# Sum passes of a four-layer graph network: single-row transfers addressed in bytes, 32 numbers a load, 39 tiles by row instead of 25

## Chip, core and metric

The kernel runs on one core of a Trainium2 chip. The metric is the device time of one execution in microseconds; the runs shown are summed up by their median.

## What is computed

Four graph layers follow each other on 6250 nodes of 128 features and 106250 edges that are sorted by their destination: an attention layer, a softmax (GAT) layer, a GIN layer and a relation layer of two steps. The last three steps each contain a plain sum over edges: a row of a table is fetched for each edge and added into the row of the edge's destination. These sums are what the change touches.

```python
    def _L2_gnn_ref(node_features, edge_index, W1, b1, W2, b2, eta, ln_gamma, ln_beta):
        ...
        src, dst = (edge_index[0], edge_index[1])
        hu = node_features[src]
        sum_hu = jax.ops.segment_sum(hu, dst, num_segments=node_features.shape[0])
        z = (1.0 + eta) * node_features + sum_hu
        ...
        def _rgcn_layer(h, src, dst, et, W, SW, b, activate, residual):
            xw = jnp.einsum('nc,rco->rno', h, W)
            msg = xw[et, src]
            agg = jax.ops.segment_sum(msg, dst, num_segments=N)
            out = h @ SW + agg
```

## The kernel before, in words

The edges are cut into tiles of 128 (831 tiles, padded to 832), one edge on each of the 128 partitions; the nodes are cut into 49 blocks of 128. An item is a pair of a tile and a block that has edges in it: 880 items. Four tiles make a tile unit (208 of them), four items make an item unit (220). The kernel is a row of stages with a barrier between them; each engine's program is written out by hand, and semaphores order the engines against each other.

A sum pass (`sum_items`) runs three times: over `gin_table`, and twice over a `rel_table` of 8 rows for each node. In it

- POOL (GpSimd) runs `gather_tiles`: for each tile one indirect DMA brings 128 rows of 512 bytes into a slot of a ring of 64 slots in on-chip memory. Before it opens a tile unit whose slots were used before, it waits for `summed`, a count of the item units that are done.
- SP goes through the tile units in order: it waits until a unit's gathers have landed, and counts `landed` up by one.
- TensorE, for each item unit, loads four slot numbers and one unit number from `K.numbers` into registers, waits for `landed`, multiplies four membership matrices (128 edges by 128 nodes) with the four gathered tiles, and counts `summed`.
- VectorE builds the membership matrices (`member`, four buffers) and adds the four products to the sums in `K.acc` (`add_sums`).
- Some tiles are not gathered by POOL but "by row": every 32nd tile except the first (T = 32, 64, ... 800: 25 tiles) is brought by 128 single-row DMAs from SP (T = 64, 128, ...: 12 tiles) or ScalarE's queue (T = 32, 96, ...: 13 tiles) into one of four extra slots. ScalarE has nothing else to do in a sum pass. The engine first loads 8 row numbers from `list_by_row` into registers, then issues 8 DMAs (`BURST`), and so on. SP does one such burst behind each `landed` that it counts, for a tile of the next round of 64:

```python
                sp.wait_ge(gathered[n], arrived[n])
                if by_row:
                    rows.after_landed(sp, T)
                sp.sem_inc(landed, 1)
                ...
                    rows.bring(sp, mybir.EngineType.SP, coming, n * BURST)
```

`build_graph` writes the two lists of row numbers (`row_list0`, `row_list1`) to device memory once, near the start of the kernel; each sum pass reads its list back.

Of the kernel before, what the change touches and what calls it, by code (L numbers as in the profile page):

```python
# [4 lines left out]
P = 128  # L5
F32 = mybir.dt.float32
BF16 = mybir.dt.bfloat16
I32 = mybir.dt.int32
ALU = mybir.AluOpType
ACT = mybir.ActivationFunctionType  # L10
AX = mybir.AxisListType

D = 128
# [23 lines left out]
class Step:  # L37


    def __init__(self, i, s, per):  # L40
        self.i, self.s, self.per = i, s, per
# [312 lines left out]
def build_graph(nc, g, K, x, row_lists):  # L354
# [4 lines left out]
    NT = G * P  # L359
    with ExitStack() as ctx:  # L360
        M = Memory(nc, ctx, K, "prep")
        dst_rows, src_rows, type_rows = edge_rows(g, K)
# [10 lines left out]
        spare = K.member[:, :, :, :].rearrange("p a k d -> p (a k d)").bitcast(I32)  # L373
        rel_i, hand, hand_slot = spare[:, 0:NT], spare[:, NT:2 * NT], M.within(K.acc, 5 * NT, [P, NT], I32)
        rel_ready, lists_kept, hand_chain = M.sem("rel_ready"), M.sem("lists_kept"), M.sem("hand_chain")
        consts = M.sem("consts")
# [13 lines left out]
        @block.sync  # L390
        def _(sp):
            load_nodes(sp, 0, NB // 2)
            sp.dma_start(row_lists[0].rearrange("p (g c) -> p g c", c=P), src_rows[:, :, :]).then_inc(lists_kept, 16)
            sp.wait_ge(rel_ready, 1)
            sp.dma_start(row_lists[1], rel_i[:, :]).then_inc(lists_kept, 16)
            sp.wait_ge(lists_kept, 2 * 16)
# [16 lines left out]
        def _(dve):  # L413
# [79 lines left out]
            for a in range(len(arrays)):  # L493
                if a == 1:
                    by_hand()
                dve.wait_ge(table_ready, a + 1)
# [237 lines left out]

def row_slot(T):

    return TILE_RING + T // BY_ROW % ROW_SLOTS


def gather_tiles(nc, pool, K, g, table, index, gathered, summed, opened, by_row=False):  # L740


    slots = TILE_RING // UNIT
    for v in range(g.tile_units):
        if v >= slots:
            last_item = (v - slots) * UNIT + UNIT - 1 + g.blocks - 1
            pool.wait_ge(summed, last_item // UNIT + 1)
        pool.sem_inc(opened, 1)
        for k in range(UNIT):
            at = v * UNIT + k  # L750
            if by_row and at % BY_ROW == 0 and at:
                continue
            slot = row_slot(at) if at % BY_ROW == 0 else at % TILE_RING
            pool.indirect_dma_start(out=K.ring[:, slot, 0:D], out_offset=None, in_=table,  # L754
                                    in_offset=bass.IndirectOffsetOnAxis(ap=index[:, at:at + 1], axis=0),
                                    ).then_inc(gathered[v % slots], 16)
# [10 lines left out]
class ByRow:  # L767


    def __init__(self, nc, g, K, table, list_by_row, rows_in, summed):  # L770
        self.nc, self.g, self.K, self.table, self.list, self.rows_in, self.summed = nc, g, K, table, list_by_row, rows_in, summed

    def after_free(self, eng, T):

        if T >= BY_ROW * (ROW_SLOTS + 1):
            eng.wait_ge(self.summed, (T - BY_ROW * ROW_SLOTS + self.g.blocks - 1) // UNIT + 1)
# [11 lines left out]
    def after_landed(self, eng, T):  # L788

        m = T // BY_ROW  # L790
        eng.wait_ge(self.rows_in[m % ROW_SLOTS], 16 * P * (m // ROW_SLOTS + (m % ROW_SLOTS > 0)))

# [152 lines left out]
def sum_items(nc, g, K, name, table, index, row_list):  # L945

    with ExitStack() as ctx:
        M = Memory(nc, ctx, K, name)
# [4 lines left out]
        opened = M.sem("opened")  # L953
        list_by_row = M.sb("list_by_row", [P, g.groups, P], I32)
        list_in, rows_in = M.sem("list_in"), [M.sem(f"rows_in{b}") for b in range(ROW_SLOTS)]
        rows = ByRow(nc, g, K, table, list_by_row, rows_in, summed)
        tiles = g.tile_units * UNIT
        block = ctx.enter_context(nc.Block())

        @block.gpsimd  # L960
        def _(pool):
            gather_tiles(nc, pool, K, g, table, index, gathered, summed, opened, by_row=True)

        @block.sync
        def _(sp):
            sp.dma_start(list_by_row[:, :, :], row_list.rearrange("p (g c) -> p g c", c=P)).then_inc(list_in, 16)
            sp.wait_ge(list_in, 16)
            arrived, slots = [0] * (TILE_RING // UNIT), TILE_RING // UNIT
            for v in range(g.tile_units):
                T, n = v * UNIT, v % slots  # L970
                by_row = v and T % BY_ROW == 0
                arrived[n] += 16 * (UNIT - 1 if by_row else UNIT)
                sp.wait_ge(gathered[n], arrived[n])
                if by_row:
                    rows.after_landed(sp, T)
                sp.sem_inc(landed, 1)  # L976
                coming = (v // slots + 1) * TILE_RING
                if coming < tiles:
                    if n == 0:
                        rows.after_free(sp, coming)  # L980
                    rows.bring(sp, mybir.EngineType.SP, coming, n * BURST)

        @block.scalar
        def _(act):
            act.wait_ge(list_in, 16)
            for T in range(BY_ROW, tiles, 2 * BY_ROW):
                rows.after_free(act, T)
                for n in range(P // BURST):
                    rows.bring(act, mybir.EngineType.Activation, T, n * BURST)

# [820 lines left out]
class Kept:  # L1811


    def __init__(self, nc, ctx, g):
        def sb(name, shape, dt=F32):
            return ctx.enter_context(nc.sbuf_tensor(name, shape, dt))
# [16 lines left out]
        self.rows = sb("row_numbers", [P, CHUNK_RING * PER_CHUNK, UNIT], I32)  # L1833
        self.ring = sb("ring", [P, CHUNK_RING * CHUNK + ROW_SLOTS, ROW1])
        self.member = sb("member", [P, RING, UNIT, P])
# [71 lines left out]
```

## Time and profile before

| what | before |
|---|---|
| median of 3 runs | 6488.56 us (6488.51 to 6488.71) |
| profiled execution, its own time | 6494.99 us |
| span of that execution's instructions | 6493.2 us |
| busy share of PE, VectorE, ScalarE, POOL | 50%, 52%, 16%, 65% |

The time is that of the whole execution; the span runs from the first to the last profiled instruction. All times of single instructions, waits and stretches come from the one profiled execution and count from the start of its span. Engines are PE (TensorE matmuls), PEld (TensorE weight loads), DVE (VectorE), ACT (ScalarE), POOL (GpSimd) and SP. A "q" behind the name of an engine means its instruction queue: register loads, waits and the issue of DMAs. No engine is busy over the whole span, since the stages have different limits; the three sum passes are read stage by stage.

### The profile page before, as it was taken

How to read it: one execution, taken by the hardware profiler on the slowest of the kernel's cores; microseconds unless marked ns; L12 is line 12 of the kernel's file. 1: busy time of each engine (PE TensorE's matmuls, PEld its weight loads, DVE VectorE, ACT ScalarE, POOL GpSimd, SP SyncE). 2: the span in 40 equal slices, each digit the busy share in tenths (PEclk: the TensorE clock that was granted, in tenths of full speed). 3: DMA queues.
4: the chain of work that ended last, by engine and by line, in shares of the span. 5: the costliest groups of instructions: out<-in, count | busy, mean ns of one | idle time of the engine just before them, and what ended most of it. 6: DMA issues, size and time to landing. Idle time of an engine off the chain costs nothing. (4 is left out here: it accounts for less than half of the span.)

```text
span 6493.2 us, 126912 instructions
## 1 busy us (share of the span) xinstructions
PE 3250.7 (50%) x16357; PEld 2654.2 (41%) x16358; DVE 3390.0 (52%) x10621; ACT 1023.8 (16%) x4116; POOL 4215.0 (65%) x4632
## 2 busy tenths in 40 slices
PE   4666666684444444402444445844444483444441
PEld 3555555543444444401333334433333343333331
DVE  5666666665666666674433334733333343333334
ACT  1111111133444444410000001400000020000000
POOL 3777777525766666525777776477777716777773
PEclk9777777755666565555555556855555585555555
DMA  2111111101211111111111111311111131111111
GB/s 61 49 48 49 48 48 48 34 16 44 56 50 50 50 50 49 44 30 46 54 55 55 54 55 62 145 51 54 55 55 55 53 158 60 55 55 54 55 54 42
DMA packets 228690, 357.21 MB, mean 55 GB/s; under 512 B 107537, under 2 KB 148900, under 8 KB 228212
## 3 DMA queue, kind: packets, MB, share of 16 engines
q0 software_dynamic: 132256, 274.73, 15.2%
q1 hardware_dynamic: 82268, 74.12, 3.3%
q10 hardware_dynamic: 13688, 4.21, 0.3%
q14 instruction: 450, 3.69, 0.2%
q8 instruction: 28, 0.46, 0.0%
HBM read 290.61 MB, written 62.12 MB: 54 GB/s over the span
## 5 line engine op out<-in xcount | busy, mean ns | idle before, releaser
L1011 PE MATMUL bank<-ring,member 128*128 x5280 | 1353.6, 437 | 1950.0 <-SPq L976 1259.9
L940 DVE TENSOR_TENSOR acc<-acc,bank 128x128 f32 x3520 | 1004.9, 285 | 2006.8 <-PE bank L1011 1552.6
L1011 PEld LDWEIGHTS bank<-ring,member 128*128 128x128 f32 x5280 | 1164.6, 325 | 2138.8 <-issue 2138.8
L754 POOL DMA_INDIRECT ring<-rel_table,rel_tile x1614 | 1543.2, 956 | 674.2 <-issue 438.9
L1101 POOL DMA_INDIRECT ring<-soft_table,row_numbers x880 | 849.3, 965 | 393.5 <-issue 265.8
L754 POOL DMA_INDIRECT ring<-in_x,src_tile x832 | 845.2, 1016 | 288.8 <-issue 266.6
L754 POOL DMA_INDIRECT ring<-gin_table,src_tile x807 | 773.0, 958 | 262.8 <-issue 221.8
L1229 PE MATMUL bank<-ring,member 128*128 128x132 f32 x1760 | 428.6, 419 | 611.9 <-ACT member L1167 477.1
L1229 PEld LDWEIGHTS bank<-ring,member 128*128 128x128 f32 x1760 | 377.5, 313 | 632.1 <-issue 533.6
L814 DVE TENSOR_TENSOR member<-col,node 128x512 f32<-128x512 f32 x660 | 455.4, 690 | 39.6 <-issue 39.1
L911 PE MATMUL bank<-own,attn_member_t 128*128 x1760 | 363.9, 371 | 60.0 <-issue 54.5
L911 PEld LDWEIGHTS bank<-own,attn_member_t 128*128 128x128 f32 x1760 | 309.3, 264 | 104.6 <-issue 104.6
L920 PE MATMUL bank<-ring,attn_gated 128*128 x1760 | 347.9, 363 | 7.1 <-DVE attn_gated L887 5.9
L920 PEld LDWEIGHTS bank<-ring,attn_gated 128*128 128x128 f32 x1760 | 325.2, 276 | 20.0 <-issue 13.3
L875 DVE TENSOR_TENSOR attn_product<-bank,ring 128x128 f32<-128x128 f32 x880 | 194.5, 283 | 233.4 <-SPq L764 174.8
L1356 DVE TENSOR_TENSOR acc<-acc,bank 128x132 f32 x880 | 255.7, 291 | 104.4 <-PE bank L1229 5.3
L903 PE MATMUL bank<-ident_b,attn_member_b 128*128 128x128 bf16 x880 | 103.9, 252 | 356.8 <-DVE attn_member_b L814 356.8
L1621 POOL TENSOR_TENSOR ring<-ring,affine 128x128 f32<-128x128 f32 x147 | 66.7, 454 | 280.8 <-DVE ring L1572 237.4
L903 PEld LDWEIGHTS bank<-ident_b,attn_member_b 128*128 128x128 bf16 x880 | 58.5, 108 | 406.5 <-DVE attn_member_b L814 274.7
L856 ACT ACTIVATE attn_gate<-attn_logit 128x4 f32<-128x4 f32 x220 | 45.2, 205 | 1020.5 <-DVE attn_logit L882 1020.5
L1457 ACT ACTIVATE rel_nodes_root<-rel_nodes_moments,eps 128x1 f32<-128x1 f32 x49 | 14.4, 295 | 1114.3 <-DVE rel_nodes_moments L1452 1114.3
L1152 ACT COPY peak<-soft_node_u 128x4 f32 x880 | 170.0, 193 | 105.7 <-ACT peak L1152 13.8
(271 smaller groups left out, 4222.2 us busy)
## 6 DMA issues: line engine op xcount, KB each, us to landing
ring<-rel_table ACTq DMA_DIRECT2D x3328, 0.5 KB
ring<-rel_table SPq DMA_DIRECT2D x3072, 0.5 KB
ring<-gin_table ACTq DMA_DIRECT2D x1664, 0.5 KB
ring<-rel_table,rel_tile POOLq DMA_INDIRECT x1614, 2.5
rel_table<-gin_nodes_rows SPq DMA_DIRECT2D x49, 512.0 KB, 2.6
rel_table<-rel_nodes_rows SPq DMA_DIRECT2D x49, 512.0 KB, 2.6
ring<-gin_table SPq DMA_DIRECT2D x1536, 0.5 KB
ring<-soft_table,row_numbers POOLq DMA_INDIRECT x880
```

The costliest lines, as they stand in the source:

```text
L754: pool.indirect_dma_start(out=K.ring[:, slot, 0:D], out_offset=None, in_=table, in_offset=bass.IndirectOffsetOnAxis(ap=index[:, at:at + 1] ...
L814: return nc.vector.tensor_tensor(K.member[:, u.s % RING, :, :] if out is None else out, bcast(K.col[:, :], 1, UNIT), K.node[:, bass.ds(u.a ...
L875: last = nc.vector.tensor_tensor(product[:, k, :], bank_q[u.s % 2][:, k * P:(k + 1) * P], at_slot(K, slot[k], D), ALU.mult)
L903: last = nc.tensor.transpose(turned_view(u)[:, k, :], member_b[:, u.s, k, :], K.ident_b[:, :])
L911: last = nc.tensor.matmul(bank_q[u.s % 2][:, k * P:(k + 1) * P], member_t[:, u.s % 2, k, :], at_block(K.own, b[k], D), start=True, stop=True)
L920: last = nc.tensor.matmul(bank_s[u.s % 2][:, k * P:(k + 1) * P], gated[:, u.s % 2, k, :], at_slot(K, slot[k], D), start=True, stop=True)
L940: nc.vector.tensor_tensor(into, into, banks[u.s % 2][:, k * P:(k + 1) * P], ALU.add).then_inc(added, 1)
L1011: last = nc.tensor.matmul(banks[u.s % 2][:, k * P:(k + 1) * P], K.member[:, u.s, k, :], at_slot(K, slot[k], D), start=True, stop=True)
L1101: pool.indirect_dma_start(out=K.ring[:, u.s * CHUNK + k, 0:ROW1], out_offset=None, in_=table, in_offset=bass.IndirectOffsetOnAxis(ap=index ...
L1152: nc.scalar.copy(K.peak[:, bass.ds(registers[0][k], 1), :].rearrange("p a h -> p (a h)"), node_u[:, u.s % 2, k, TOPMOST, :]).then_inc(peak ...
L1229: last = nc.tensor.matmul(sum_of(j, k), K.member[:, j, k, :], K.ring[:, u.s * CHUNK + j * UNIT + k, 0:W], start=True, stop=True)
L1356: nc.vector.tensor_tensor(into, into, sum_of(j, k), ALU.add).then_inc(added, 1)
```

## The change

The two lists now hold byte offsets instead of row numbers (VectorE multiplies source number and relation row number by 512 when it writes them). A single-row DMA names 512 one-byte elements that start at the offset in a register, where before it named 128 four-byte elements of a row whose number was in a register. A load now fills 32 registers instead of 8. Every 16th tile from T = 48 on is a candidate; of five candidates in a row SP takes those with T/16 mod 5 equal to 0 or 2 (19 tiles), ScalarE's queue those with 1 or 3 (20 tiles), POOL keeps the fifth (10 tiles). Together 39 tiles are brought by row, in 8 extra slots. SP issues up to 13 rows behind each `landed` that it counts, for a tile whose slot should be free by then.

```diff
-BY_ROW, ROW_SLOTS, BURST = 32, 4, 8
+BY_ROW, ROW_SLOTS, BURST = 16, 8, 32
+BY_SP, BY_ACT, OF, FIRST_BY_ROW, ROWS_PER_UNIT = (0, 2), (1, 3), 5, 48, 13
...
-            nc.vector.tensor_copy(rel_i[:, :], rel_f.rearrange("p g c -> p (g c)")).then_inc(rel_ready, 1)
-
-            def by_hand():
+            for into, rows in zip(row_bytes, (src_f, rel_f)):
+                nc.vector.tensor_scalar(into, rows.rearrange("p g c -> p (g c)"), float(4 * D), None,
+                                        ALU.mult).then_inc(bytes_ready, 1)
...
+def tile_slot(T):
+
+    return T % TILE_RING if T % BY_ROW else TILE_RING + T // BY_ROW % ROW_SLOTS
+
+
+def tiles_by_row(g, turns):
+
+    return [T for T in range(FIRST_BY_ROW, g.tile_units * UNIT, BY_ROW) if T // BY_ROW % OF in turns]
...
+        self.flat, self.last = table.rearrange("n d -> (n d)").bitcast(U8), (table.shape[0] - 1) * 4 * D
...
+    def bring(self, eng, engine, T, r):
+
+        if r == 0 and T >= BY_ROW * ROW_SLOTS:
+            eng.wait_ge(self.summed, (T - BY_ROW * ROW_SLOTS + self.g.blocks - 1) // UNIT + 1)
+        if r % BURST == 0:
+            self.numbers[engine] = self.nc.values_load_multi_w_load_instructions(
+                self.list[T % P:T % P + 1, T // P, r:r + BURST], engines=(engine,), min_val=0, max_val=self.last,
+                skip_runtime_bounds_check_because="edges name nodes of the graph")[1]
+        at = self.numbers[engine][r % BURST]
+        eng.dma_start(self.K.ring[r:r + 1, tile_slot(T), 0:D].bitcast(U8),
+                      self.flat[bass.ds(at, 4 * D)].rearrange("(a d) -> a d", a=1)
+                      ).then_inc(self.rows_in[T // BY_ROW % ROW_SLOTS], 16)
...
+def tell_landed_and_bring(sp, g, gathered, landed, rows, mine):
+
+    slots = TILE_RING // UNIT
+    arrived, waiting = [0] * slots, [(T, r) for T in mine for r in range(P)]
+    for v in range(g.tile_units):
+        T = v * UNIT
+        arrived[v % slots] += 16 * (UNIT - (T in rows.tiles))
+        sp.wait_ge(gathered[v % slots], arrived[v % slots])
+        if T in rows.tiles:
+            rows.after_rows(sp, T)
+        sp.sem_inc(landed, 1)
+        for _ in range(ROWS_PER_UNIT):
+            if waiting and (waiting[0][0] - BY_ROW * ROW_SLOTS + g.blocks) // UNIT + 3 <= v:
+                sp_row = waiting.pop(0)
+                rows.bring(sp, mybir.EngineType.SP, *sp_row)
...
-            if by_row and at % BY_ROW == 0 and at:
+            if at in by_row:
                 continue
...
-    def bring(self, eng, engine, T, first):
-
-        q, r = T // P, T % P
-        numbers = self.nc.values_load_multi_w_load_instructions(
-            self.list[r:r + 1, q, first:first + BURST], engines=(engine,), min_val=0, max_val=self.table.shape[0] - 1,
-            skip_runtime_bounds_check_because="edges name nodes of the graph")[1]
-        for j in range(BURST):
-            eng.dma_start(self.K.ring[first + j:first + j + 1, row_slot(T), 0:D],
-                          self.table[bass.ds(numbers[j], 1), :]).then_inc(self.rows_in[T // BY_ROW % ROW_SLOTS], 16)
...
+        by_sp, by_act = tiles_by_row(g, BY_SP), tiles_by_row(g, BY_ACT)
+        by_row = ByRow(nc, g, K, M, table, by_sp + by_act, summed)
...
+            by_row.load_list(sp, row_list)
+            sp.wait_ge(by_row.list_in, 16)
+            tell_landed_and_bring(sp, g, gathered, landed, by_row, by_sp)
...
+            act.wait_ge(by_row.list_in, 16)
+            for T in by_act:
+                for r in range(P):
+                    by_row.bring(act, mybir.EngineType.Activation, T, r)
```

SP's instructions at the start of the first sum pass, before the change. ISA is one instruction that makes a byte offset out of a row number in a register (the trace calls it FUSED_REGOPS); register moves and bare semaphore waits are not listed here.

```order
171 L966 DMA gin_list_by_row<-row_list 128x896
172 L781 TENSOR_LOAD gin_list_by_row
173 L785 ISA
174 L785 DMA ring<-gin_table 1x128
175 L785 ISA
176 L785 DMA ring<-gin_table 1x128
177 L785 ISA
178 L785 DMA ring<-gin_table 1x128
```

The same place on SP after the change. A wait is shown at the instruction behind it, under the first name that its semaphore had in the program: here each is the landing of one tile unit's gathers, behind which `landed` is counted; the row of the first load carries those of the units 0 to 3.

```order
171 L762 DMA gin_list_by_row<-row_list 128x896
172 L769 TENSOR_LOAD gin_list_by_row [waits attn_logit,fold_zeroed,fold_iotas,fold_loaded,fold_chain]
173 L773 DMA ring<-gin_table 1x512 x13
174 L773 DMA ring<-gin_table 1x512 [waits fold_ident_ready]
175 L773 DMA ring<-gin_table 1x512 x12
176 L773 DMA ring<-gin_table 1x512 [waits fold_turned]
177 L773 DMA ring<-gin_table 1x512 x5
178 L769 TENSOR_LOAD gin_list_by_row
179 L773 DMA ring<-gin_table 1x512 x7
180 L773 DMA ring<-gin_table 1x512 [waits fold_turned_out]
181 L773 DMA ring<-gin_table 1x512 x12
```

The ISA row ahead of each DMA is gone, a load stands ahead of 32 DMAs instead of 8, and 13 DMAs stand between two landings instead of 8; the first ones stand behind unit 3.

ScalarE's queue at the start of the first sum pass, before (the pattern of load, ISA and DMA is SP's) and then after:

```order
1651 L983 UNCONDITIONAL_BRANCH
1652 L781 TENSOR_LOAD gin_list_by_row
1653 L785 ISA
1654 L785 DMA ring<-gin_table 1x128
1655 L785 ISA
1656 L785 DMA ring<-gin_table 1x128
```

```order
1651 L1000 UNCONDITIONAL_BRANCH
1652 L769 TENSOR_LOAD gin_list_by_row
1653 L773 DMA ring<-gin_table 1x512 x32
1654 L769 TENSOR_LOAD gin_list_by_row
1655 L773 DMA ring<-gin_table 1x512 x32
1656 L769 TENSOR_LOAD gin_list_by_row
```

Nothing but loads and single-row DMAs is left on ScalarE's queue. On POOL the pass had 807 gathers and now has 793.

## Rows read from the trace of the kernel before

**Rows 1.** POOL's gathers by pass: ns min/median/max, first and last start; idle before:

```profile
L754 POOL DMA_INDIRECT ring<-gin_table,src_tile x807: 938/944/1456, 2973.7 to 4003.4; - x162
  issue: 221.8, 726
  PE bank L1011: 35.9, 80
...
L754 POOL DMA_INDIRECT ring<-rel_table,rel_tile x807: 938/944/1461, 4191.8 to 5219.1; - x162
...
L754 POOL DMA_INDIRECT ring<-rel_table,rel_tile x807: 938/944/1442, 5366.4 to 6395.2; - x162
```

**Rows 2.** Timeline of POOL in the first pass (start, us, what, idle before):

```profile
3012.84 0.94 POOL L754 DMA_INDIRECT ring<-gin_table,src_tile  x1 [0.30 <-issue]
3014.09 0.94 POOL L754 DMA_INDIRECT ring<-gin_table,src_tile  x1 [0.30 <-issue]
```

**Rows 3.** Timeline of POOL at its longest wait in the first pass:

```profile
3064.27 0.94 POOL L754 DMA_INDIRECT ring<-gin_table,src_tile  x1 [11.79 <-PE bank L1011]
```

**Rows 4.** Timeline of all engines at the end of the first pass:

```profile
4003.45 0.94 POOL L754 DMA_INDIRECT ring<-gin_table,src_tile  x1 [0.30 <-issue]
...
4009.93 1.57 DVE L940 TENSOR_TENSOR acc<-acc,bank 128x128 f32 x4 [4.84 <-PE bank L1011]
```

**Rows 5.** Timeline of PE where it catches up after a wait:

```profile
3044.57 2.07 PE L1011 MATMUL bank<-ring,member 128*128 x8 [26.72 <-SPq L976]
3048.67 2.07 PE L1011 MATMUL bank<-ring,member 128*128 x8 [2.02 <-DVE acc L940]
```

**Rows 6.** SP's landings in the first pass (line L976):

```profile
L976 SPq EVENT_SEMAPHORE  x208: 17/17/24522, 2975.8 to 4007.4; - x104
```

**Rows 7.** Waits of SP in the first pass (us, times, longest):

```profile
SPq L976 <- DMA ring<-gin_table,src_tile: 195.9, 152, 6.7
SPq L976 <- DMA ring<-gin_table: 40.3, 13, 24.6
```

**Rows 8.** Timeline of ScalarE's queue: first 140 DMAs, seven inside a burst:

```profile
2976.49 73.49 ACTq L785 DMA_DIRECT2D ring<-gin_table  x140
...
2981.32 2.54 ACTq L785 DMA_DIRECT2D ring<-gin_table  x7
```

**Rows 9.** Timeline of SP's queue inside a burst (seven DMAs):

```profile
2991.77 2.67 SPq L785 DMA_DIRECT2D ring<-gin_table  x7
```

**Rows 10.** Instructions of the single-row DMAs (line L785, all passes for the first two):

```profile
L785 ACTq FUSED_REGOPS  x4992: 37/37/43, 2976.4 to 6289.5; - x200
L785 SPq FUSED_REGOPS  x4608: 37/37/43, 2980.7 to 6324.1; - x192
...
L785 ACTq DMA_DIRECT2D ring<-gin_table x1664: 228/229/536, 2976.5 to 3898.4; - x185
L785 SPq MOVE ring<-gin_table x1536: 29/29/37, 2980.8 to 3932.2; - x192
L785 SPq DMA_DIRECT2D ring<-gin_table x1536: 224/225/324, 2980.9 to 3932.3; - x192
```

**Rows 11.** Instructions of the node loads (line L387, in a loop over blocks):

```profile
L387 SPq MOVE x_nodes<-in_x x24: 29/29/29, 40.4 to 59.2; - x24
...
L387 SPq DMA_DIRECT2D x_nodes<-in_x x24: 342/342/406, 40.5 to 59.2; - x24
```

**Rows 12.** Loads of 8 list entries into registers (line L781):

```profile
L781 ACTq TENSOR_LOAD <-gin_list_by_row x208: 547/828/967, 2975.8 to 3894.2; - x104
L781 SPq TENSOR_LOAD <-gin_list_by_row x192: 683/688/879, 2980.0 to 3928.5; - x192
```

**Rows 13.** Loads of 4 (L726) and of 16 (L1083) numbers into registers:

```profile
L726 DVEq TENSOR_LOAD <-numbers x880: 338/345/579, 133.9 to 6396.7; - x176
...
L1083 ACTq TENSOR_LOAD <-numbers x55: 1012/1022/1220, 1536.8 to 2761.6; - x55
L1083 DVEq TENSOR_LOAD <-numbers x55: 1096/1101/1115, 1555.4 to 2772.8; - x55
```

More of the change, by code:

```diff
@@ L8 @@
 I32 = mybir.dt.int32
+U8 = mybir.dt.uint8
 ALU = mybir.AluOpType
@@ L373, in build_graph @@
         spare = K.member[:, :, :, :].rearrange("p a k d -> p (a k d)").bitcast(I32)
-        rel_i, hand, hand_slot = spare[:, 0:NT], spare[:, NT:2 * NT], M.within(K.acc, 5 * NT, [P, NT], I32)
-        rel_ready, lists_kept, hand_chain = M.sem("rel_ready"), M.sem("lists_kept"), M.sem("hand_chain")
+        row_bytes = [spare[:, j * NT:(j + 1) * NT] for j in range(2)]
+        hand, hand_slot = item_mod.bitcast(I32), M.within(K.acc, 5 * NT, [P, NT], I32)
+        bytes_ready, lists_kept, hand_chain = M.sem("bytes_ready"), M.sem("lists_kept"), M.sem("hand_chain")
         consts = M.sem("consts")
@@ L392, in _ @@
             load_nodes(sp, 0, NB // 2)
-            sp.dma_start(row_lists[0].rearrange("p (g c) -> p g c", c=P), src_rows[:, :, :]).then_inc(lists_kept, 16)
-            sp.wait_ge(rel_ready, 1)
-            sp.dma_start(row_lists[1], rel_i[:, :]).then_inc(lists_kept, 16)
+            for j in range(2):
+                sp.wait_ge(bytes_ready, j + 1)
+                sp.dma_start(row_lists[j], row_bytes[j]).then_inc(lists_kept, 16)
             sp.wait_ge(lists_kept, 2 * 16)
@@ L475, in _, with by_hand_slots @@
             nc.vector.tensor_copy(K.cut_back[:, :, 1:CHUNK + 1], by_chunk[:, :, ::-1])
[L476 to L478 removed]
+            for into, rows in zip(row_bytes, (src_f, rel_f)):
+                nc.vector.tensor_scalar(into, rows.rearrange("p g c -> p (g c)"), float(4 * D), None,
+                                        ALU.mult).then_inc(bytes_ready, 1)
+            def by_hand_slots():
                 slot, tile = row(K.numbers, SLOT_NO), row(tile_i, SLOT_NO)
@@ L494, in _ @@
                 if a == 1:
-                    by_hand()
+                    by_hand_slots()
                 dve.wait_ge(table_ready, a + 1)
@@ L732, in at_block, with __init__, load_list, after_rows @@
     return t[:, bass.ds(b, 1), start:start + n].rearrange("p a d -> p (a d)")
-def row_slot(T):
-    return TILE_RING + T // BY_ROW % ROW_SLOTS
-def gather_tiles(nc, pool, K, g, table, index, gathered, summed, opened, by_row=False):
+def tile_slot(T):
+    return T % TILE_RING if T % BY_ROW else TILE_RING + T // BY_ROW % ROW_SLOTS
+def tiles_by_row(g, turns):
+    return [T for T in range(FIRST_BY_ROW, g.tile_units * UNIT, BY_ROW) if T // BY_ROW % OF in turns]
+class ByRow:
+    def __init__(self, nc, g, K, M, table, tiles, summed):
+        self.nc, self.g, self.K, self.summed, self.tiles = nc, g, K, summed, tiles
+        self.flat, self.last = table.rearrange("n d -> (n d)").bitcast(U8), (table.shape[0] - 1) * 4 * D
+        self.list = M.sb("list_by_row", [P, g.groups, P], I32)
+        self.list_in, self.rows_in = M.sem("list_in"), [M.sem(f"rows_in{b}") for b in range(ROW_SLOTS)]
+        self.numbers = {}
+    def load_list(self, eng, row_list):
+        eng.dma_start(self.list[:, :, :], row_list.rearrange("p (g c) -> p g c", c=P)).then_inc(self.list_in, 16)
+    def bring(self, eng, engine, T, r):
[9 more added lines that the diff above has]
+                      ).then_inc(self.rows_in[T // BY_ROW % ROW_SLOTS], 16)
+    def after_rows(self, eng, T):
+        brought = sum(t <= T and (T - t) % (BY_ROW * ROW_SLOTS) == 0 for t in self.tiles)
+        eng.wait_ge(self.rows_in[T // BY_ROW % ROW_SLOTS], 16 * P * brought)
@@ L743, in gather_tiles @@
+def gather_tiles(nc, pool, K, g, table, index, gathered, summed, opened, by_row=()):
     slots = TILE_RING // UNIT
@@ L750, in gather_tiles @@
             at = v * UNIT + k
-            if by_row and at % BY_ROW == 0 and at:
+            if at in by_row:
                 continue
-            slot = row_slot(at) if at % BY_ROW == 0 else at % TILE_RING
-            pool.indirect_dma_start(out=K.ring[:, slot, 0:D], out_offset=None, in_=table,
+            pool.indirect_dma_start(out=K.ring[:, tile_slot(at), 0:D], out_offset=None, in_=table,
                                     in_offset=bass.IndirectOffsetOnAxis(ap=index[:, at:at + 1], axis=0),
@@ L953, in sum_items @@
         opened = M.sem("opened")
[L954 to L957, printed above, removed]
+        by_sp, by_act = tiles_by_row(g, BY_SP), tiles_by_row(g, BY_ACT)
+        by_row = ByRow(nc, g, K, M, table, by_sp + by_act, summed)
         block = ctx.enter_context(nc.Block())
@@ L961, in _ @@
         def _(pool):
-            gather_tiles(nc, pool, K, g, table, index, gathered, summed, opened, by_row=True)
+            gather_tiles(nc, pool, K, g, table, index, gathered, summed, opened, by_sp + by_act)
         @block.sync
         def _(sp):
[L966 to L981, printed above, removed]
+            by_row.load_list(sp, row_list)
+            sp.wait_ge(by_row.list_in, 16)
+            tell_landed_and_bring(sp, g, gathered, landed, by_row, by_sp)
         @block.scalar
         def _(act):
[L985 to L989, printed above, removed]
+            act.wait_ge(by_row.list_in, 16)
+            for T in by_act:
+                for r in range(P):
+                    by_row.bring(act, mybir.EngineType.Activation, T, r)
         @block.vector
@@ L1833, in __init__ @@
         self.rows = sb("row_numbers", [P, CHUNK_RING * PER_CHUNK, UNIT], I32)
-        self.ring = sb("ring", [P, CHUNK_RING * CHUNK + ROW_SLOTS, ROW1])
+        self.ring = sb("ring", [P, TILE_RING + ROW_SLOTS, ROW1])
         self.member = sb("member", [P, RING, UNIT, P])
```

9 lines of the change are left out of this document (removed).

## The prediction, made before the changed kernel ran

> **What bounds the kernel now.** I read the three sum passes first, since only they change. The view of POOL's gathers [rows 1] shows them as one row of 807 for each pass; the first starts at 2973.7 us and the last at 4003.4 us, and the other two passes take 1027.3 and 1028.8 us between the same points. The timeline [rows 2] shows the pace: a gather starts every 1.25 us, 0.94 of it busy and 0.30 between two. 806 x 1.25 = 1007.5 us, so of 1029.7 us only 22 are anything else: one wait of 11.79 us [rows 3] and some slower gathers. POOL's own pace bounds a pass. The pass ends with VectorE's last additions at 4011.5 us [rows 4], 1037.8 us after the first gather.
>
> The others have room, but not much of it. A tile unit costs POOL 807 x 1.25 / 208 = 4.85 us. PE, where it catches up after a wait, needs 4.10 us for an item unit [rows 5], which is 4.10 x 220/208 = 4.34 us for a tile unit. SP spends 2975.8 to 4007.4 us on its 208 landings [rows 6], of which it waits 195.9 us for gathers and 40.3 us for tiles by row [rows 7]: it works 795 us, on 1536 rows, 192 loads and 208 landings. So SP is busy three quarters of a pass that POOL bounds, and what SP does late, PE gets late, since SP counts `landed` in the same queue that issues rows.
>
> **What the change takes from POOL.** 14 gathers in each pass, 14 x 1.25 = 17.5 us. It also takes away the first stall: today the tile T = 32 needs 128 rows from ScalarE's queue, whose first 140 DMAs take 73.5 us [rows 8], 0.525 us each, 67 us a tile, while POOL reaches that tile after 32 x 1.25 = 40 us; PE then waits 26.7 us [rows 5] and POOL 11.79. The first tile by row becomes T = 48, wanted after 60 us, and by the prices below it takes 50.
>
> **What a row costs on SP.** Inside a burst seven DMAs take 2.67 us to the end of the last [rows 9], so a row takes (2.67 - 0.225) / 6 = 0.4075 us: a FUSED_REGOPS of 37 ns, a MOVE of 29, the DMA's issue of 225 [rows 10] and three gaps of 39. The change removes FUSED_REGOPS and its gap. MOVE I keep: it stands on the node loads' DMA line too, once for each of those 24 DMAs whose address is in a register [rows 11]. A row then takes 0.4075 - 0.037 - 0.039 = 0.3315 us. Below, if MOVE went too, 0.264; above, if 512 one-byte elements cost the issue what a DMA of 128 rows does, 0.342 instead of 0.225 [rows 11], 0.449. I take 0.3315, since the DMA still moves one run of 512 bytes.
>
> **What a load of 32 registers costs.** The trace has none. Eight take 0.688 us on SP and 0.828 on ScalarE's queue [rows 12]; four take 0.345 and sixteen 1.101 on VectorE's, sixteen 1.022 on ScalarE's [rows 13]. By VectorE's two rows a register costs 0.063 us and 32 cost 2.1. By ScalarE's 8 and 16 it costs 0.024, and 32 cost 1.41, the lower bound. By the dearest row for each register, 0.828 / 8 = 0.104, 32 cost 3.3, the upper bound. I take 2.0, near the line through 4 and 16, since those two read the same list. So four times as many registers in a load save little: 8 rows paid 0.688, 32 pay about 2.0.
>
> **SP's sum.** I first check the prices on the pass as it is: 1536 x 0.4075 = 626 and 192 x 0.688 = 132 leave 37 of the 795 us, 0.09 us for each of 400 loads and landings (gaps, the counting itself). Afterwards: 19 tiles are 2432 rows, 806 us; 76 loads at 2.0 are 152; 284 loads and landings at 0.09 are 26. Sum 984 us instead of 795. For each tile unit in which SP issues 13 rows that is 13 x 0.3315 + 13/32 x 2.0 + 0.1 = 5.2 us, and POOL's new pace is 793 x 1.25 / 208 = 4.77. SP is the slower one. It falls behind by some 0.4 us a unit, PE follows SP, and POOL in time waits on `summed`.
>
> SP starts its rows when unit 3 has landed: the 16th gather starts at 15 x 1.25 = 18.75 us, and a landing is counted 3 to 4 us later (the last one of the pass 4.0 [rows 1, 6]), so at 22. It issues its last row at 22 + 984 = 1006 us. That is in about unit 192 of 208 (2432 / 13 = 187 units from unit 3 on, and a few without a row since the next tile's slot isn't free by the rule). The 16 units behind it have long been gathered, but PE gets them only then and takes 16 x 4.34 = 69 us, VectorE's last additions 2. The pass ends at 1077 us instead of 1037.8: 39 us longer, 118 us for three. Nothing else hides it: every other engine of the pass waits for `landed`.
>
> **ScalarE's queue** brings 20 tiles, 2560 rows. Its row is (2.54 - 0.229) / 6 = 0.385 us [rows 8, 10]; taking SP's MOVE of 29 ns for its own leaves three gaps of 30 ns, so without FUSED_REGOPS it is 0.318. A burst of 8 takes 8 x 0.525 = 4.20 us, which leaves 1.12 for a load and what goes with it, 0.29 beyond the load. 2560 x 0.318 + 80 x 2.29 = 997 us, so its last tile, T = 816 in unit 204, is issued 1000 us after the first gather. With 3 us to land, 4 units of 4.34 and 2 for the end, this path alone would end at 1022 us. It is hidden behind SP's 1077, and it has 16 us against today's end if SP were quick.
>
> Edits that cost nothing: the second multiplication in `build_graph` is one VectorE instruction early in the kernel, at most about 1 us; the extra slots and the list's other unit move no work.
>
> **The sum.** 6495.0 us (the profiled execution) + 118 = 6613; that execution is 6.4 us above the median, so 6607 for the median.
>
> **Rivals.**
> *POOL stays the bound, and the kernel is faster.* If SP keeps up, a pass is 792 x 1.25 = 990, 10 for slower gathers and 8 from the last gather's start to the end [rows 4], 1008: 30 us less, 90 for three, 6400. What decides is SP: 22 + 26 + 71 + (2432 rows + 76 loads) must be under 1008, so rows and loads under 889 us, where I have 806 + 152 = 958. It needs rows of 0.303 us at my load, or loads of 1.1. The point where it equals today's end is 919: rows of 0.315, or loads of 1.48. For it speaks that SP's gaps of 39 ns could shrink to ScalarE's 30 (0.313 for a row), and the lower bound of a load, 1.41, which alone gives 1077 - 76 x 0.59 = 1032 us, 6 less a pass, 6471. The gain then lies between 6400 and 6471. The Trainium skill's page "Perfetto Trace Analysis", section DMA Optimizations, takes this side: it says that balancing over the engines that can issue DMAs may help where issuing is the limit. The trace agrees that issuing is POOL's limit, but SP has only 236 us free.
> *It comes out even*: rows and loads near 919 us, 6476 to 6501.
> *The load is paid by the register at the dearest row.* 3.3 us a load: 76 x 1.3 = 99 us more a pass, 138 in all, 6902. Against it: 16 registers at 0.064 to 0.069 each [rows 13]. The Trainium skill's page "Runtime: NRT & Kernel Launch", section Instruction fetch mechanics, puts such a load at about 200 ns a register even in bulk, which would be 6.4 us and, as an estimate, some 7600; the rows of 8 and of 16 registers, 0.104 and 0.069 at most, do not agree with it.
> *The change does not do what it says*, because a DMA in bytes is dearer to issue: 0.117 us on 2432 rows, 285 us more a pass, 7460. The byte count and the one contiguous run speak against it.
>
> **Chances and range.** SP becomes the bound, slower: 0.51, with 6540 to 6700 of its own (loads of 1.7 to 2.4 us). POOL or ScalarE's queue bounds, faster: 0.32. Even: 0.07. Dear loads: 0.06; dear issue: 0.04. Faster by over 0.2% (13 us, what a measurement of this kernel can tell from no change) 0.32, within it 0.07, slower 0.61. The range leaves out the two dear cases and a little at both ends: 6395 to 6720.
>
> **What would show it.** In the changed profile: 793 gathers a pass, still 0.94 us, but from about unit 100 on with waits for PE; SP's queue without long waits for gathers up to its last row, near 1006 us after the first gather; rows at 0.33 us with MOVE and no FUSED_REGOPS, loads near 2.0 us; PE's idle time released by SP all along, then units 4.1 us apart for some 70 us at the end of each pass; no wait of 26 us at the start. The prediction is wrong if a load of 32 is nearer 1.4 us and a row nearer 0.31: then SP waits for gathers again and the pass ends with POOL.

## The result: 3.0% slower, and both row queues run late

The changed kernel takes 6683.92 us (median of 4 runs, 6679.39 to 6692.39), the kernel before 6488.64 us (6488.51 to 6493.08) beside it. The ratio is 1.0301, 95% interval [1.0283, 1.0319]: 195 us slower. The forecast was 6607 us, slower, with 6395 to 6720.

All of it lies in the three sum passes. In the profiled execution (its own time 6692.39 us) they end 1102.9, 1104.7 and 1102.5 us after their first gather; before it was 1037.8, 1035.2 and 1036.8. That is 200 us, where the two profiled executions differ by 197.

The view by line of the first pass, after. It answers to [rows 1] and [rows 10]; SP's and ScalarE's DMAs are given as ns min/median/max, first and last start, POOL's gathers as busy us, mean ns, then idle time and what ended it:

```profile
L773 ACTq MOVE ring<-gin_table x2560: 29/29/29, 2974.4 to 4060.8; - x197
L773 ACTq DMA_DIRECT2D ring<-gin_table x2560: 228/229/555, 2974.4 to 4060.9; - x197
L773 SPq MOVE ring<-gin_table x2432: 29/29/37, 2993.8 to 4027.3; - x188
L773 SPq DMA_DIRECT2D ring<-gin_table x2432: 224/225/559, 2993.9 to 4027.3; - x188
...
L813 POOL DMA_INDIRECT ring<-gin_table,src_tile x793 | 770.6, 972 | 296.8 <-issue 223.2 <-PE bank L1027 68.5 <-POOLq L1897 5.1
```

FUSED_REGOPS is gone, MOVE stayed, the median issue is the one of before. But SP issues its last row 1057 us after the first gather (at 2969.9) and ScalarE's queue 1091 us after it. The largest issue on SP rose from 324 [rows 10] to 559 ns. POOL now waits 68.5 us for PE.

The loads of 32, in the same view (they answer to [rows 12]):

```profile
L769 ACTq TENSOR_LOAD <-gin_list_by_row x80: 2012/2283/2456, 2972.3 to 4048.1; - x80
L769 SPq TENSOR_LOAD <-gin_list_by_row x76: 2030/2160/2227, 2991.7 to 4011.8; - x76
```

SP's waits in the first pass (us, times, longest; they answer to [rows 7]):

```profile
SPq L793 <- DMA ring<-gin_table: 46.1, 9, 20.3
SPq L793 <- DMA ring<-gin_table,src_tile: 24.7, 5, 6.7
```

SP waited 195.9 us for gathers before and 24.7 now: its queue is full. The wait of 20.3 us is the last one, for the tile T = 816 that ScalarE's queue brings. PE's timeline shows it at the end of the first pass (start, us, what, idle before). The second block has VectorE's work for the last units, `member` (L846) and additions (L972):

```profile
4030.27 2.07 PE L1027 MATMUL bank<-ring,member 128*128 x8 [0.27 <-issue]
4032.57 2.07 PE L1027 MATMUL bank<-ring,member 128*128 x8 [0.24 <-DVE member L846]
...
4039.95 2.07 PE L1027 MATMUL bank<-ring,member 128*128 x8 [0.57 <-DVE member L846]
4042.27 2.07 PE L1027 MATMUL bank<-ring,member 128*128 x8 [0.25 <-DVE member L846]
...
4062.48 2.07 PE L1027 MATMUL bank<-ring,member 128*128 x8 [7.04 <-SPq L793]
...
4069.46 1.15 PE L1027 MATMUL bank<-ring,member 128*128 x8 [0.43 <-DVE member L846]
```

```profile
4067.02 1.57 DVE L972 TENSOR_TENSOR acc<-acc,bank 128x128 f32 x4
4068.51 0.68 DVE L846 TENSOR_TENSOR member<-col,node 128x512 f32<-128x512 f32 x1
4069.18 1.58 DVE L972 TENSOR_TENSOR acc<-acc,bank 128x128 f32 x4
4071.23 1.57 DVE L972 TENSOR_TENSOR acc<-acc,bank 128x128 f32 x4 [0.46 <-DVE acc L972]
```

From 4027.93 us, when SP has issued its last row, PE runs through the units that are left, mostly 2.3 us apart (POOL's last gather starts at 4031.2, so it is late too); then it stands 7.04 us for T = 816, does the last four units, and the pass ends at 4072.80.

One more thing differs. The first issue behind a load is a longer one in both kernels, and is left out here. Of the others, counted over the single records of the trace, 0.07% took over 0.240 us before; now it is 25% of SP's and 29% of ScalarE's, and the means are 0.244 and 0.252 us instead of 0.225 and 0.229. The page's section on DMA queues shows that the transfers themselves became longer (packets, MB, share of 16 engines; q10 carries ScalarE's rows, the first fence is of before):

```profile
q0 software_dynamic: 132256, 274.73, 15.2%
...
q10 hardware_dynamic: 13688, 4.21, 0.3%
```

```profile
q0 software_dynamic: 130912, 271.97, 17.8%
...
q10 hardware_dynamic: 19064, 5.60, 0.8%
```

39% more packets on q10 take 2.7 times the share (as far as one digit tells), and POOL's gathers, fewer than before, take 17.8% instead of 15.2%. So the experiments ask first: is it the byte form, the long bursts, or the two queues together?

### The profile page after: what moved, and what is told of

The parts are those of the page before. It is cut to its first block and busy times, and to the rows that moved or that the text cites. A ratio compares the mean times of both kernels' runs of the same rounds, so it can differ in the third digit from the quotient of the medians.

```text
span 6690.6 us, 127291 instructions
## 1 busy us (share of the span) xinstructions
PE 3229.7 (48%) x16357; PEld 2638.5 (39%) x16358; DVE 3392.8 (51%) x10622; ACT 1022.8 (15%) x4116; POOL 4214.5 (63%) x4590
## 3 DMA queue, kind: packets, MB, share of 16 engines
q0 software_dynamic: 130912, 271.97, 17.8%
## 5 line engine op out<-in xcount | busy, mean ns | idle before, releaser
L972 DVE TENSOR_TENSOR acc<-acc,bank 128x128 f32 x3520 | 1002.2, 285 | 2200.9 <-PE bank L1027 1765.8
L846 DVE TENSOR_TENSOR member<-col,node 128x512 f32<-128x512 f32 x660 | 455.6, 691 | 42.5 <-issue 39.8
L952 PEld LDWEIGHTS bank<-ring,attn_gated 128*128 128x128 f32 x1760 | 322.7, 274 | 20.3 <-issue 13.4
```

Of the source, the lines that this page charges most:

```text
L846: return nc.vector.tensor_tensor(K.member[:, u.s % RING, :, :] if out is None else out, bcast(K.col[:, :], 1, UNIT), K.node[:, bass.ds(u.a ...
L952: last = nc.tensor.matmul(bank_s[u.s % 2][:, k * P:(k + 1) * P], gated[:, u.s % 2, k, :], at_slot(K, slot[k], D), start=True, stop=True)
L972: nc.vector.tensor_tensor(into, into, banks[u.s % 2][:, k * P:(k + 1) * P], ALU.add).then_inc(added, 1)
```

## Experiments

The kernel before ran beside each group, at 6486.19 to 6503.0 us (medians 6490.67 to 6498.2). Everything that follows in one table, of the first pass: rows for each us (all single rows by the time from the first row's issue to the last one's), issues over 0.240 us (SP / ScalarE's queue, worked out as above), last row and end of the pass in us after the first gather.

| kernel | rows | rows/us | slow issues | last row SP / ScalarE | pass | ratio to before |
|---|---|---|---|---|---|---|
| changed | 4992 | 4.59 | 25% / 29% | 1057 / 1091 | 1103 | 1.0301 |
| e1: 25 tiles, bytes | 3200 | 3.39 | 2.5% / 7.4% | 947 / 905 | 1027 | 0.9933 |
| e2: SP's 19 only | 2432 | - | 1.7% | 999 / - | 1047 | 1.0079 |
| e3: ScalarE's 20 only | 2560 | - | 0.3% | - / 1032 | 1044 | 0.9979 |
| e4: 39, row numbers | 4992 | 4.12 | 0 / 0 | 1217 / 1209 | 1257 | 1.1008 |
| e5: 39, loads of 8 | 4992 | 4.19 | 3% / 8% | 1141 / 1194 | 1206 | 1.0702 |
| e6: 33 tiles | 4224 | 4.51 | 3% / 9% | 942 / 924 | 1031 | 0.9977 |
| e7: half rows | 4992 | 4.62 | 19% / 23% | 1053 / 1085 | 1097 | 1.0263 |
| e8: no loads | 4992 | 4.72 | 63% / 71% | 1062 / 1063 | 1111 | 1.0338 |
| e9: 28 tiles, loads of 16 | 3584 | 3.73 | 3% / 6% | 966 / 875 | 1034 | 0.9978 |
| e10: half gathers | 4992 | 4.70 | 12% / 18% | 1036 / 1066 | 1078 | 1.0192 |
| e11: 25 tiles, short turns | 3200 | 3.35 | 2% / 7% | 958 / 919 | 1023 | 0.9925 |

**Byte addresses alone** (the kernel before, with 25 tiles and loads of 8; the lists hold byte offsets, as in the changed kernel):

```diff
...
-            eng.dma_start(self.K.ring[first + j:first + j + 1, row_slot(T), 0:D],
-                          self.table[bass.ds(numbers[j], 1), :]).then_inc(self.rows_in[T // BY_ROW % ROW_SLOTS], 16)
+            eng.dma_start(self.K.ring[first + j:first + j + 1, row_slot(T), 0:D].bitcast(U8),
+                          self.table.rearrange("n d -> (n d)").bitcast(U8)[bass.ds(numbers[j], 4 * D)]
+                          .rearrange("(a d) -> a d", a=1)).then_inc(self.rows_in[T // BY_ROW % ROW_SLOTS], 16)
```

> The kernel before with byte addresses alone: 25 tiles by row, 8 registers a load. Both theories: FUSED_REGOPS is gone, a row inside a burst takes 0.318 us instead of 0.385 on ScalarE's queue, so the first tile (T = 32) lands after 128 x 0.318 + 16 x 1.12 = 59 us instead of 67 and the first stall is some 8 us shorter in each pass; POOL still bounds. About 6465 us (-0.4%). Theory 'shared' (an issue gets slow only while the other queue issues rows at the same pace): few slow issues, since bursts of 8 seldom coincide. Rival 'bytes' (the one-byte DMA itself is sometimes slow): a quarter of all issues above 0.24 us, as in the changed kernel.

6450.91 us, ratio 0.9933 [0.9919, 0.9946]. Byte addresses are a gain by themselves; the loss comes with the 39 tiles.

**One queue alone** (the whole change, but only SP's tiles by row, or only ScalarE's; POOL gathers the others):

```diff
-BY_SP, BY_ACT, OF, FIRST_BY_ROW, ROWS_PER_UNIT = (0, 2), (1, 3), 5, 48, 13
+BY_SP, BY_ACT, OF, FIRST_BY_ROW, ROWS_PER_UNIT = (0, 2), (), 5, 48, 13
```

> The changed kernel with ScalarE's 20 tiles given back to POOL: SP brings 19 tiles, POOL 813. Theory 'ScalarE's queue was the bound, and slow issues need both queues': issue times on SP flat at 0.225 us; SP's sum 2432 x 0.318 + 76 x 2.16 + 39 = 976 us, last row 1000 us after the first gather, PE then catches up at about 2.4 us an item unit, 40 us; the pass ends near 1040, about 6490 us. Rival 'bytes or long bursts make slow issues on one queue too': SP's sum 50 us longer, pass 1090, about 6650 us. Rival 'SP's telling is the bound, PE needs 4.1 us a unit behind it': 1071 us a pass, 6590 us.

```diff
-BY_SP, BY_ACT, OF, FIRST_BY_ROW, ROWS_PER_UNIT = (0, 2), (1, 3), 5, 48, 13
+BY_SP, BY_ACT, OF, FIRST_BY_ROW, ROWS_PER_UNIT = (), (1, 3), 5, 48, 13
```

> The changed kernel with SP's 19 tiles given back to POOL: ScalarE's queue brings 20 tiles, POOL 812, SP only counts landings. Theory 'slow issues need both queues': ScalarE's queue works 2560 x 0.3185 + 80 x 2.58 + 12 = 1034 us, pass 1048, about 6520 us, issues flat at 0.229 us except the one behind a load. Rival 'bytes or long bursts': another 57 us of slow issues, pass 1105, about 6690 us, as slow as with both queues.

SP alone: 6543.17 us, 1.0079 [1.0063, 1.0094], 53 more than expected; its last row came at 999 us as expected, the pass ended 7 us later than expected. ScalarE alone: 6481.81 us, 0.9979 [0.9955, 1.0003], with a wide spread (6462.28 to 6511.59; the profiled execution, 6508.22, is of its upper end), so its total is unclear; its last row at 1032 us is as expected. Neither queue is slow by itself: the long bursts and the byte form do not make slow issues. Together the same queues come 59 us later each.

**39 tiles by row numbers, loads of 32** (the lists hold row numbers again):

```diff
...
-        eng.dma_start(self.K.ring[r:r + 1, tile_slot(T), 0:D].bitcast(U8),
-                      self.flat[bass.ds(at, 4 * D)].rearrange("(a d) -> a d", a=1)
+        eng.dma_start(self.K.ring[r:r + 1, tile_slot(T), 0:D], self.table[bass.ds(at, 1), :]
```

> The changed kernel with row numbers and four-byte elements instead of byte addresses: 39 tiles, 32 registers a load, FUSED_REGOPS back. A row takes 0.385 us on ScalarE's queue again: 2560 x 0.385 + 80 x 2.58 + 20 = 1212 us, pass about 1225, about 7050 us. Theory 'shared': the pace inside bursts is that of the kernel before, at which no issue was slow, so issues are flat at 0.229 us. Rival 'long bursts make it': slow issues stay, another 50 us a pass, 7200 us. Theory 'bytes': flat too.

7150.24 us, 1.1008 [1.0991, 1.1025], the pass 32 us later than expected, since SP needs 1217 us for its rows. Both queues are busy to the end, with as many rows, and of some 4800 issues one is slow: at 4.1 rows a us they do not disturb each other.

**39 tiles in bytes, loads of 8** (`BURST` 8 instead of 32):

> The whole change, but 8 offsets a load again instead of 32. ScalarE's queue pays 8 x 0.3185 + 1.13 us for 8 rows (0.46 us a row), so its 2560 rows take 1180 us, and with the last units a pass ends near 1195 us after the first gather, about 6960 us in all. That holds if both queues issue undisturbed; if the short bursts of both queues still slow each other as the long ones do (a quarter of the issues 0.06 to 0.1 us longer), ScalarE's last row comes near 1225 us and the whole takes about 7060. If loads of 32 save nothing, the pass stays near 1103 us and the whole near 6680.

6957.6 us, 1.0702 [1.0685, 1.0718]: the undisturbed forecast. At 4.2 rows a us few issues are slow, and loads of 32 instead of 8 are worth some 270 us here, in spite of what they collide with.

**33 tiles** (`BY_SP, BY_ACT, OF = (1,), (0,), 3`):

> The whole change, but 33 tiles by row instead of 39 (SP 16, ScalarE 17, POOL 799 gathers). With issues as slow as in the changed kernel ScalarE's 2176 rows take 17/20 of 1089, 926 us, and SP's last row comes near 895 us, both ahead of POOL's end: 799 x 1.25 us, some 10 of slower gathers and 8 behind the last one make a pass of about 1015 us, 6425 us in all, some 25 below the kernel with bytes and 25 tiles. If POOL's gathers themselves are slowed by the two queues, the pass stays above 1027 us and the whole above 6451.

6483.98 us, 0.9977 [0.9968, 0.9986]: faster than before, slower than with bytes and 25 tiles. The rows are ready in time, POOL bounds the pass, and its gathers are slower, as the second case said (more of it below).

**Half of each row** and **no loads** test what the two queues share:

```diff
-        eng.dma_start(self.K.ring[r:r + 1, tile_slot(T), 0:D].bitcast(U8),
-                      self.flat[bass.ds(at, 4 * D)].rearrange("(a d) -> a d", a=1)
+        eng.dma_start(self.K.ring[r:r + 1, tile_slot(T), 0:D // 2].bitcast(U8),
+                      self.flat[bass.ds(at, 2 * D)].rearrange("(a d) -> a d", a=1)
```

> The whole change, but each single-row transfer brings only the first 256 of a row's 512 bytes (the other half of these rows is left out, so their sums are of stale data). If the two queues slow each other by the bytes that they move, the issues over 0.24 us nearly vanish and ScalarE's last row comes near 1091 - 50 = 1040 us after the first gather, the pass ends near 1052 and the whole takes about 6535. If they do so by the number of transfers, a quarter of the issues stays slow and the time stays within 15 us of 6684.

6669.44 us (two runs), ratio 1.0263 [1.0245, 1.0282], and 19 to 23% of the issues stay slow. It is the number of transfers and hardly their bytes.

```diff
-        if r % BURST == 0:
+        if r == 0 and T in (self.tiles[0], FIRST_BY_ROW):
```

> The whole change with its loads left out: each queue loads 32 offsets once a pass and uses them for all its tiles (so these tiles hold the wrong rows). The rows stay 4992 a pass, and 76 + 80 loads of 2.15 to 2.28 us go. If the two queues together have a ceiling near what they reached in the changed kernel (2432 + 2480 rows in 1040 us, 4.7 a us), the time that the loads took goes into slower issues: the last row still comes 1050 to 1070 us after the first gather, the pass ends near 1080 and the whole takes about 6620. If an issue is slow for another reason, and each keeps its mean of 244 to 252 ns, ScalarE's rows take 2560 x 0.34 = 870 us, POOL bounds the pass at about 1015 and the whole takes about 6425.

6711.03 us (two runs), ratio 1.0338 [1.0320, 1.0357]: taking 154 loads, 342 us of the two queues' time, out of each pass gains nothing, and the whole is a little slower. This decides for a ceiling. The same rows, in the view by line, and SP's wait for rows at the end:

```profile
L773 ACTq DMA_DIRECT2D ring<-gin_table x2560: 228/297/1560, 2972.0 to 4030.7; - x197
...
L773 SPq DMA_DIRECT2D ring<-gin_table x2432: 227/286/1415, 2991.4 to 4029.0; - x188
```

```profile
SPq L793 <- DMA ring<-gin_table: 25.9, 2, 25.2
```

```profile
4055.41 2.07 PE L1027 MATMUL bank<-ring,member 128*128 x8 [9.55 <-SPq L793]
```

The time of the loads went into the issues: the median is 0.29 us instead of 0.225, the longest 1.56. 4992 rows take 1058.7 us, 4.7 a us. The last row is issued at 4030.7 us and PE gets its tile at 4055.41, 24.7 us later; in the kernel with ScalarE's queue alone that took 1.6 us (3996.0 to this row):

```profile
3997.58 2.07 PE L1027 MATMUL bank<-ring,member 128*128 x8 [20.57 <-SPq L793]
```

So issued transfers stand in line behind the queues, and the slow issues are the line reaching back to SP and ScalarE. This tail is why the pass ends 31 us later than I expected. (Here the same 32 rows are read all the time. That does not make them dear to move: SP's packets of 512 bytes take 78 ns in the mean, 87 in the changed kernel.)

The line, and where it stands, can be read from the single packet records of the first pass. The nth packet of 512 bytes on q1 is SP's nth row; a gather shows as 16 packets of 4096 bytes on q0.

| kernel | median from the end of SP's issue to the start of the row's packet, us | packets of over 0.6 us in a gather, of 16 |
|---|---|---|
| before | 0.67 | 0.02 |
| e2: SP's 19 only | 0.63 | 0.01 |
| e4: 39, row numbers | 0.64 | 0.02 |
| e6: 33 tiles | 0.92 | 0.41 |
| changed | 12.4 | 0.88 |
| e8: no loads | 24.8 | 0.76 |

In the changed kernel, too, a row waits 12 us behind its issue. And the gathers suffer in one packet of the 16: of the 602 gathers whose packets stand apart from the next one's, 514 have exactly one packet of over 0.6 us, while the mean of the 15 others is 241 ns (213 before). So the rows of both queues and one sixteenth of every gather meet on one path.

**Half of each gather** asks whether POOL's gathers use up the same ceiling:

```diff
-            pool.indirect_dma_start(out=K.ring[:, tile_slot(at), 0:D], out_offset=None, in_=table,
-                                    in_offset=bass.IndirectOffsetOnAxis(ap=index[:, at:at + 1], axis=0),
+            n = P // 2 if by_row else P
+            pool.indirect_dma_start(out=K.ring[0:n, tile_slot(at), 0:D], out_offset=None, in_=table,
+                                    in_offset=bass.IndirectOffsetOnAxis(ap=index[0:n, at:at + 1], axis=0),
```

> The whole change, but each of POOL's gathers in the sum passes brings 64 rows instead of 128 (the other 64 of each tile are left out, so the sums are of stale data). The single-row transfers and the loads stay as they are. If the ceiling of the two queues is what gathers and single rows share, the issues over 0.24 us nearly vanish and ScalarE's last row comes 1025 to 1040 us after the first gather. If it is the two queues' own, as many issues stay slow and that row comes at 1085 to 1095 again; the pass then ends at about 1103 as in the changed kernel, since ScalarE's queue and not POOL ends it.

6618.28 us (two runs), ScalarE's last row at 1066 us: between the two cases, with 12 and 18% of slow issues instead of 25 and 29. Gathers take a part of what the rows need, and the rows alone still come close to the ceiling. That the issues of SP and ScalarE get faster when only POOL's transfers are cut speaks for a shared part behind the issue, in the transfers. The rival, a shared part ahead of them that is short of time for both queues, would explain neither this nor the 12 us between issue and packet.

The Trainium skill, page "DMA: Bandwidth & Descriptors", section "Why a DMA increments its semaphore by 16 and not by 1", has a rule that would make such a ceiling: a transfer from SP's or ScalarE's queue goes to the lowest-numbered of the core's 16 DMA engines, as many as it uses, and each engine that it uses posts one write to the semaphore. The runs agree as far as they show it: with SP's tiles alone 2432 rows are 2432 packets of 512 bytes and as many of 4, one engine's share a row, and one packet in 16 of a gather is held up; the records do not number the engines. The Trainium skill's page "Perfetto Trace Analysis", section "DMA Instruction — HWDGE (DVE, Sync)", says that the profiled length of an issue does not hold the movement of the data; the 24.7 us show it.

**A better version.** First 28 tiles (`BURST` 16, `BY_SP, BY_ACT, OF = (1, 5), (3, 6), 7`), then 25 tiles with short turns of SP:

> Byte offsets, 16 a load, 28 tiles by row (SP 14, ScalarE 14, POOL 804 gathers), the first at T = 48. By the ceiling the two queues are far below it: 3584 rows in some 900 us, 4.0 a us, where 39 tiles by row number ran undisturbed at 4.1. POOL then bounds the pass with undisturbed gathers: 804 x 1.25 us, 5 to 10 of slower gathers and 8 behind the last, 1018 to 1023 us, 6436 to 6451 in all and a ratio of 0.991 to 0.993. If rows in bursts disturb POOL's gathers below the ceiling too, as with 33 tiles, the pass stays near 1029 us and the ratio near 0.996.

6478.09 us, 0.9978 [0.9969, 0.9987]: the second case. POOL's gathers in the first pass of five kernels, in the view by line:

The kernel with SP's tiles alone, then with ScalarE's alone, 33 tiles, 28 tiles, and 25 tiles with short turns:

```profile
L813 POOL DMA_INDIRECT ring<-gin_table,src_tile x813 | 792.5, 975 | 252.7 <-issue 241.3 <-PE bank L1027 6.4 <-POOLq L1897 5.1
```

```profile
L813 POOL DMA_INDIRECT ring<-gin_table,src_tile x812 | 773.7, 953 | 252.6 <-issue 227.1 <-PE bank L1027 20.4 <-POOLq L1897 5.1
```

```profile
L813 POOL DMA_INDIRECT ring<-gin_table,src_tile x799 | 779.8, 976 | 248.9 <-issue 237.1 <-PE bank L1027 6.7 <-POOLq L1897 5.1
```

```profile
L813 POOL DMA_INDIRECT ring<-gin_table,src_tile x804 | 782.6, 973 | 250.1 <-issue 234.6 <-PE bank L1027 10.4 <-POOLq L1897 5.1
```

```profile
L813 POOL DMA_INDIRECT ring<-gin_table,src_tile x807 | 770.1, 954 | 251.1 <-issue 226.1 <-PE bank L1027 19.8 <-POOLq L1897 5.1
```

The median gather is 944 to 947 ns in all five; the mean is 973 to 976 in the three in which SP issues up to 13 rows behind a landing, with ScalarE's queue silent too, and 953 where SP brings none. Against the last row, slower gathers and longer gaps between them cost the 28 and 33 tiles 25 and 31 us a pass, fewer waits for PE give 9 and 13 back, and 3 and 8 gathers less save only 4 and 10.

```diff
-BY_ROW, ROW_SLOTS, BURST = 16, 8, 32
-BY_SP, BY_ACT, OF, FIRST_BY_ROW, ROWS_PER_UNIT = (0, 2), (1, 3), 5, 48, 13
+BY_ROW, ROW_SLOTS, BURST = 16, 8, 8
+BY_SP, BY_ACT, OF, FIRST_BY_ROW, ROWS_PER_UNIT = (1,), (3,), 4, 48, 8
```

> Byte offsets in 25 tiles, 8 a load, with the changed kernel's spacing (first tile T = 48, eight slots) and SP at up to 8 rows behind a landing instead of 13. As many rows as in the kernel with bytes and 25 tiles. If long bursts of SP are what made a gather in ten slow on POOL (mean 973 to 976 ns with 28 and 33 tiles, 959 in that kernel), the mean falls back to 959, and without the wait at the start the pass ends near 1024 us, 6445 in all, a ratio near 0.9925. If the spacing makes them slow, the mean stays near 974 and the pass near 1036, a ratio near 0.998.

6445.98 us, 0.9925 [0.9908, 0.9941], with the mean back at 954 ns and the pass at 1023 us, as the first case said. It is the fastest kernel here, 46 us below the one before, though its interval overlaps that of bytes and 25 tiles alone. Whether the length of SP's turns or its number of rows (1536 here, 1792 and more in the others) makes gathers slow, these runs do not separate; the cause stays open.

## Why the prediction was right in its sign and 77 us short

- **The sign and the mechanism** held: POOL lost 14 gathers, and a pass now ends with the row queues. POOL's waits for PE begin to grow at about gather 248, unit 65, not 100 (4.3 us up to 3281 us, 64.2 us after it). There was no wait of 26 us at the start, the longest for a unit being 7.04 us.
- **A row on SP**: MOVE stayed and FUSED_REGOPS went, as I had it. Undisturbed rows are 0.318 us apart (median over the records), 0.0135 less than 0.3315, which is 33 us a pass to the good.
- **A load of 32**: 2.16 us on SP and 2.28 on ScalarE's queue, where I took 2.0: 12 and 22 us. The line through 4 and 16 gave 2.1. The dear rival, 3.3 us, fell; so does the estimate of 200 ns a register that I quoted from the Trainium skill, page "Runtime: NRT & Kernel Launch", section "Instruction fetch mechanics": 2.16 and 2.28 us for 32 registers are 68 and 71 ns each.
- **SP's sum**, 984 us and a last row at 1006, was 51 us short. Slow issues cost 45 (0.019 us on some 2360 issues), loads 12, and waits for tiles of ScalarE's queue, which the sum did not have, 12 (of the 46.1 us in the view, 13.5 and 20.3 stand behind SP's last row). What stands between rows, loads and landings cost 15: in the kernel with SP's tiles alone SP works 977 us, and 773 for rows and 163 for loads leave 41, where the sum had 26. Cheaper rows give back 33. Together these make 51. SP alone did come at 999.
- **The failed step in the sum is that two queues were priced each for itself.** 2432 and 2560 rows, by their own pace, ask for (2432/975 + 2560/1028) = 5.0 rows a us together (SP alone from 24 to 999 us, ScalarE's queue alone from 4 to 1032). They get 4.7, counted while both issue. No row of before could show it, since 3200 rows at 0.385 to 0.4075 us stayed under it. If the later of the two queues alone stands for the change without the ceiling, its passes end 1047 to 1056 us after their first gather (the three of SP alone) instead of 1103 to 1105: by this estimate the ceiling is 154 of the 200 us. The other 46 SP's queue would have cost by itself, as forecast in kind.
- **"It is hidden behind SP's 1077"** failed: ScalarE's queue, forecast to end at 1000 us, ends at 1091 (80 loads at 0.28 more are 22 us, slow issues 56; some 12 go with the loads, 0.42 us for each instead of 0.29, by the 1030 us that ScalarE's queue takes alone), and its last tile ends the pass. It adds little, though: PE, running on without its 7.04 us, would have ended at about 1097.
- **The catch-up of PE** was misread. The 4.10 us for an item unit in [rows 5] equals SP's own turn, a burst of 8 rows (8 x 0.4075 + 0.688 for the load + 2 x 0.09 = 4.13), though the row names VectorE for what ended the idle time. A later unit of that timeline, before the change, names SP:

```profile
3056.92 2.07 PE L1011 MATMUL bank<-ring,member 128*128 x8 [2.08 <-SPq L976]
```

  Without SP in the way a unit takes 2.3 us, and even that is VectorE's pace more than PE's: 1.57 us of additions and 0.69 of `member` fill it, and most of PE's idle times of 0.25 us in the rows above end with `member`. The 71 us behind SP's last row (16 units and VectorE's end) became 40. So two misses of opposite sign, +51 and -31, leave the total near by luck: 1077 + 51 - 31 + 6 = 1103.
- **POOL stays the bound** (the faster rival) needed rows and loads under 889 us on SP. It fell in the changed kernel, but it is what happens with 25 to 33 tiles. The balancing that I cited from the Trainium skill, page "Perfetto Trace Analysis", section "DMA Optimizations", found its end early: 28 and 33 tiles by row are slower than 25 with the same byte addresses, and 39 lose.

## What to carry to other kernels

When two engines' queues both issue small DMAs, work out the sum of their rates and hold it against the highest that any trace shows; a price for each queue alone is not enough (here 4.1 a us ran free and 4.7 was the end). Before you take a stretch for an engine's own pace, look at when the engine that feeds it hands over, and at more than one row: units 4.1 us apart were the feeder's pace, though the first row named another engine. And test the parts of a change apart, since here the cheaper address gained 0.7% while the larger share of work that it was meant to pay for cost more.

## What the hardware showed that I had not expected

- Single-row transfers of SP's and ScalarE's queues have one common ceiling of about 4.7 a us on this kernel, with 256 bytes as with 512; when they are pressed against it, issues grow from 0.225 to 0.29 us in the median and a row's packet starts 24.8 us after its issue instead of 0.6 (no loads; 12.4 in the changed kernel). One packet of the 16 of a gather is held up with them.
- A row's address in bytes costs the issue nothing (225 and 229 ns as before) and takes a row from 0.4075 to 0.318 us on SP and from 0.385 to 0.318 on ScalarE's queue.
- POOL's gathers grow from 953 to 975 ns in the mean when SP issues 19 tiles by row and ScalarE's queue none, with medians of 947 and 944 ns; the cause is open.
